# Attention weights of one graph layer: one score maximum for all sources and one exponential per edge, in place of a maximum per target node

### What does this kernel compute?

```python
scores = h_src @ a_s + h_tgt @ a_t            # one score per edge
mx = maximum(segment_max(scores, tgt), -1e9)  # maximum over the edges of one target
ex = exp(scores - mx[tgt])
se = segment_sum(ex, tgt)
agg = segment_sum(h_src * (ex / (se[tgt] + 1e-10))[:, None], tgt)
h_combined = h + agg
...
logits = tokens @ router_w.T                  # top 2 of 8 experts
out = tokens + sum_e combine[:, e] * (gelu(tokens @ w1[e] + b1[e]) @ w2[e] + b2[e])
```

### Which lines change?

The scores of all sources are also kept in `hs_all` while the table of rows is written. Before the second layer's loop, in the block that builds the mixer's matrix, VectorE and TensorE find the one maximum over all sources and put it, negated and raised by 40, in every partition. In the loop ScalarE takes one exponential of 18 scores per partition for each tile instead of 18 of 125, VectorE multiplies the 0/1 table by it, and `maxima`, `shift`, `turn_max` and `shift_row` are gone with their four kinds of TensorE and VectorE steps. The exponential now waits for the gathered rows itself. If the scores spread over more than 104, or an end of either kind of score is beyond 4e8, `flag` is set and the slow path is taken. `ball_scale` now stands ahead of `edge_weights(j + 2, 0)`, and the first `mixer` stands ahead of the first sums.

```diff
+                    dve.tensor_tensor(hs_all[:, bass.ds(p * 2, 2)], ext[:, :, 1], smp[:, 3, :], ALU.mult)\
+                        .then_inc(b_h, 1)
                     dve.tensor_tensor(hrow[:, :, 0:D], tmpp[:, :, :], col(smp[:, 3, :], D), ALU.mult).then_inc(b_h, 1)
...
                 dve.memset(ctxs, 0.0).then_inc(m_copied, 1)
+                e = [0]
+
+                def e_step(ins):
+                    e[0] += 1
+                    ins.then_inc(m_ends, 1)
+                    dve.wait_ge(m_ends, e[0])
+
+                e_step(dve.tensor_reduce(ends[:, 0:1], hs_all[:, :], AX, ALU.max))
+                e_step(dve.tensor_scalar(opp[:, :], hs_all[:, :], -1.0, None, ALU.mult))
+                e_step(dve.tensor_reduce(ends[:, 1:2], opp[:, :], AX, ALU.max))
+                e_step(dve.tensor_scalar(opp[:, :], ht_all[:, :], -1.0, None, ALU.mult))
+                e_step(dve.tensor_reduce(ends[:, 2:3], opp[:, :], AX, ALU.max))
...
+                dve.wait_ge(m_turned, 1)
+                e_step(dve.tensor_reduce(end3[:, 3:4], ps[7][0:3, 0:T], AX, ALU.max))
+                e_step(dve.tensor_scalar(end3[:, 0:3], ident[0:3, 0:3], end3[:, 3:4], None, ALU.mult))
                 body(0)
                 with dve.Fori(1, PAIRS // M_SLOTS) as i:
                     body(i)
+                dve.wait_ge(m_turned, 2)
+
+                e_step(dve.tensor_copy(gx[:, 0:3], ps[7][:, P:P + 3]))
+                e_step(dve.tensor_scalar(gx[:, 3:4], gx[:, 0:1], -1.0, LIFT, ALU.mult, ALU.add))
+                e_step(dve.tensor_tensor(gx[:, 4:5], gx[:, 0:1], gx[:, 1:2], ALU.add))
+                e_step(dve.tensor_scalar(gx[:, 4:5], gx[:, 4:5], SPREAD, None, ALU.is_gt))
+                e_step(dve.tensor_scalar(gx[:, 1:3], gx[:, 1:3], 4e8, None, ALU.is_gt))
+                e_step(dve.tensor_tensor(gx[:, 4:5], gx[:, 4:5], gx[:, 1:2], ALU.max))
+                e_step(dve.tensor_tensor(gx[:, 4:5], gx[:, 4:5], gx[:, 2:3], ALU.max))
+                e_step(dve.tensor_scalar(gx[:, 5:6], gx[:, 4:5], -1.0, 1.0, ALU.mult, ALU.add))
+                e_step(dve.tensor_scalar(relw[:, :], relw[:, :], gx[:, 5:6], gx[:, 4:5], ALU.mult, ALU.subtract))
+                e_step(dve.tensor_copy(gx[0:1, 6:7], flag[:, :]))
+                e_step(dve.tensor_tensor(gx[0:1, 6:7], gx[0:1, 6:7], gx[0:1, 4:5], ALU.max))
+                e_step(dve.tensor_copy(flag[:, :], gx[0:1, 6:7]))
                 dve.wait_ge(m_ctx, PAIRS)
                 dve.reciprocal(fl[:, 2:3], ps[2][:, 0:1]).then_inc(m_copied, 1)
...
+                pe.wait_ge(m_ends, 5)
+                pe.transpose(ps[7][0:3, 0:T], ends[:, :], ident[0:T, 0:T]).then_inc(m_turned, 1)
+                pe.wait_ge(m_ends, 7)
+                pe.matmul(ps[7][:, P:P + 3], ones[0:3, :], end3[:, 0:3], start=True, stop=True).then_inc(m_turned, 1)
...
-                def turn_max(i, u):
-                    t = 2 * i + u
-                    wait(pe, c_vm, t + 1)
-                    wait(pe, c_E, CH * t)
-                    pe.transpose(ps[3][0:T, 0:P], vm[:, u, :], ident[:, :]).then_inc(c_vT, 1)
-
-                def shift_row(i, u):
-
-                    wait(pe, c_dg, 2 * i + u + 1)
-                    pe.matmul(ps[3][:, P:P + T], ones[0:T, :], dg[:, u, :], start=True, stop=True).then_inc(c_row, 1)
-
                 def weighted_sums(i, u):
...
                         last.then_inc(c_Y, 1)
-                        if e == 0 and ahead:
-                            turn_max(j + 2, 0)
                         if e + 2 < EX:
                             hidden(j, e + 2)
                         if e == 0 and front:
                             mixer(j + 1)
-                        if e == 0 and ahead:
-                            shift_row(j + 2, 0)
                         if e == 3 and ahead:
                             weighted_sums(j + 2, 0)
                         if e == 3 and front:
                             turn_x3(j + 1)
                         if e == 4 and front:
                             logits(j + 1)
-                        if e == 4 and ahead:
-                            turn_max(j + 2, 1)
-                        if e == 5 and ahead:
-                            shift_row(j + 2, 1)
-
-                turn_max(0, 0)
-                shift_row(0, 0)
-                turn_max(0, 1)
+
+                mixer(0)
                 weighted_sums(0, 0)
-                shift_row(0, 1)
                 weighted_sums(0, 1)
-                mixer(0)
                 turn_x3(0)
-                turn_max(1, 0)
-                shift_row(1, 0)
                 logits(0)
                 weighted_sums(1, 0)
-                turn_max(1, 1)
-                shift_row(1, 1)
                 pe.wait_ge(load_experts1, 64)
                 pipeline(pe, body)
 
...
                     t = 2 * i + u
-                    wait(act, c_row, t + 1)
-                    wait(act, c_vm, t + 1)
-                    for c in range(CH):
-                        act.activation(big[:, u, c, :], ps[3][:, P:P + T], ACT.Exp,
-                                       bias=ring[:, u, c, D + 1:D + 2]).then_inc(c_E, 1)
+                    wait(act, c_rows[u], 16 * CH * (i + 1))
+                    wait(act, c_P, t - 1)
+                    act.activation(hk[:, u, :], ring[:, u, :, D + 1], ACT.Exp, bias=gx[:, 3:4]).then_inc(c_E, 1)
 
                 def tanh(i):
...
-                def maxima(i, u):
-
-                    t = i * 2 + u
-                    wait(dve, c_rows[u], 16 * CH * (i + 1))
-                    dve.tensor_scalar(hk[:, u, :], ring[:, u, :, D + 1], hbound[:, 0:1], None, ALU.add)\
-                        .then_inc(c_hk, 1)
-                    wait(dve, c_hk, t + 1)
-                    wait(dve, c_hot, t + 1)
-                    wait(dve, c_agg, t - 1)
-                    dve.tensor_tensor(big[:, u, :, :], hot[:, u, :, :], col(hk[:, u, :], T), ALU.mult)\
-                        .then_inc(c_V, 1)
-                    wait(dve, c_V, t + 1)
-                    wait(dve, c_vT, t - 1)
-                    dve.tensor_reduce(vm[:, u, :], big[:, u, :, :].rearrange("p c d -> p d c"), AX, ALU.max)\
-                        .then_inc(c_vm, 1)
-
-                def shift(i, u):
-
-                    t = i * 2 + u
-                    step = steps(c_chain, 4 * t)
-                    ht = ht_all[:, bass.ds(t, 1)]
-                    m, s = sm[:, 0, u:u + 1], sm[:, 1, u:u + 1]
-                    wait(dve, c_vT, t + 1)
-                    step(dve.tensor_reduce(m, ps[3][0:T, 0:P], AX, ALU.max))
-                    step(dve.tensor_scalar(s, m, nbound[0:T, 0:1], ht, ALU.add, ALU.add))
-                    step(dve.tensor_scalar(s, s, -1e9, ht, ALU.max, ALU.subtract))
-
-                    step(dve.scalar_tensor_tensor(s, m, 0.0, s, ALU.is_gt, ALU.mult))
-                    wait(dve, c_row, t - 1)
-                    dve.tensor_scalar(dg[:, u, :], ident[0:T, 0:T], s, -1.0, ALU.mult, ALU.mult).then_inc(c_dg, 1)
-
                 def edge_weights(i, u):
                     t = i * 2 + u
-                    wait(dve, c_E, CH * (t + 1))
-                    dve.scalar_tensor_tensor(big[:, u, :, :], big[:, u, :, :], FAR, hot[:, u, :, :],
-                                             ALU.min, ALU.mult).then_inc(c_P, 1)
+                    wait(dve, c_hot, t + 1)
+                    wait(dve, c_E, t + 1)
+                    wait(dve, c_agg, t - 1)
+                    dve.tensor_tensor(big[:, u, :, :], hot[:, u, :, :], col(hk[:, u, :], T), ALU.mult).then_inc(c_P, 1)
 
                 def combine(i):
 
@@ -2118,7 +2097,7 @@
                     dve.tensor_tensor(tmp[:, :, :], xin[:, :, :], mid(bias1[:, :], 2), ALU.add).then_inc(c_xb, 1)
                     for u in range(2):
                         wait(dve, c_agg, 2 * i + u + 1)
-                        dve.tensor_scalar(sm[:, 5, u:u + 1], ps[u][0:T, D:D + 1], 1e-10, None, ALU.add).then_inc(c_se, 1)
+                        dve.tensor_scalar(sm[:, 5, u:u + 1], ps[u][0:T, D:D + 1], 1e-37, None, ALU.max).then_inc(c_se, 1)
                     wait(dve, c_se, 3 * i + 2)
                     dve.reciprocal(sm[:, 6, :], sm[:, 5, :]).then_inc(c_se, 1)
                     wait(dve, c_se, 3 * i + 3)
@@ -2238,29 +2217,23 @@
                     add_input(j)
                     if ahead:
                         one_hot(j + 2, 0)
-                        maxima(j + 2, 0)
                     if front:
                         combine(j + 1)
                     add_expert(j, 0)
-                    if ahead:
-                        shift(j + 2, 0)
                     if front:
                         ball_norm(j + 1)
                     add_expert(j, 1)
+                    if front:
+                        ball_scale(j + 1)
                     if ahead:
                         edge_weights(j + 2, 0)
-                    if front:
-                        ball_scale(j + 1)
                     add_expert(j, 2)
                     if front:
```

(30 more changed lines are left out.)

### Where does the old version spend its time?

The page is one execution under the profiler, slowest core; times in us unless marked ns, Lnnn a source line. Parts: engine busy times, 40 slices in busy tenths (PEclk is TensorE's granted clock), DMA queues, the critical chain, the costliest instruction groups (busy, mean ns, idle before and its releaser), DMA issues. The chain is left out here.

```text
span 3741.3 us, 53255 instructions
## 1 busy us (share of the span) xinstructions
PE 3201.7 (86%) x14540; PEld 2607.9 (70%) x14540; DVE 2413.8 (65%) x6254; ACT 1274.6 (34%) x3021; POOL 2120.2 (57%) x2093
## 2 busy tenths in 40 slices
PE   1888379999999999999997657888888888888888
PEld 1444258888888888888886646777777777777777
DVE  2777446565656565656553456787878787878784
ACT  0455023333333333333332123343333333333332
POOL 0222476666666565656530367777777777676760
PEclk7999689999999999999999578999999898989899
DMA  4222333333333333333320323333333333333330
GB/s 141 69 69 71 110 113 102 109 102 107 106 104 108 103 109 100 110 100 111 99 69 25 110 73 101 85 98 90 97 91 97 90 98 91 97 90 95 90 95 9
DMA packets 221505, 349.71 MB, mean 93 GB/s; under 512 B 61646, under 2 KB 163480, under 8 KB 221461
## 3 DMA queue, kind: packets, MB, share of 16 engines
q0 software_dynamic: 86400, 236.97, 22.4%
q1 hardware_dynamic: 135061, 112.22, 10.1%
HBM read 297.80 MB, written 51.25 MB: 93 GB/s over the span
## 5 line engine op out<-in xcount | busy, mean ns | idle before, releaser
L1546 POOL DMA_INDIRECT ring<-htab,idx x900 | 1009.0, 1121 | 267.6 <-issue 267.1
L721 POOL DMA_INDIRECT ring<-xtab,idx x900 | 948.4, 1054 | 270.7 <-issue 270.2
L1250 ACT ACTIVATE h<-ps,bn 128x250 f32<-128x250 f32 x800 | 401.8, 557 | 933.4 <-PE ps L1055 748.9
L1876 PE MATMUL ps<-ring,kT_all 128*125 128x257 f32 x1800 | 437.8, 405 | 48.4 <-DVE kT_all L2111 48.4
L1876 PEld LDWEIGHTS ps<-ring,kT_all 128*125 128x125 f32 x1800 | 360.5, 202 | 121.0 <-DVE kT_all L2111 58.6
L2025 ACT ACTIVATE h<-ps,cols 128x250 f32<-128x250 f32 x400 | 160.7, 468 | 775.4 <-PE ps L1920 774.8
L1939 PE MATMUL ps<-W,h 128*125 128x256 f32 x1600 | 415.7, 409 | 6.1 <-ACT h L2025 6.1
L1920 PE MATMUL ps<-uT,W 128*128 128x250 f32 x1600 | 397.8, 397 | 0.0
L1055 PE MATMUL ps<-h,W 128*128 128x250 f32 x1600 | 372.6, 375 | 18.4 <-ACT h L1250 18.4
L1183 PE MATMUL ps<-Wo,h 128*125 128x256 f32 x1600 | 380.4, 381 | 3.8 <-ACT h L1250 1.2
L1055 PE MATMUL ps<-uT,W 128*128 128x250 f32 x1600 | 379.1, 379 | 1.8 <-ACT h L1250 1.8
(11 more groups left out here) (308 smaller groups left out, 4172.7 us busy)
## 6 DMA issues: line engine op xcount, KB each, us to landing
ring<-xtab,idx POOLq DMA_INDIRECT x900, 2.8
ring<-htab,idx POOLq DMA_INDIRECT x900
htab<-hrow SPq DMA_DIRECT2D x25, 252.0 KB
nslow_d<-zeros SPq DMA_DIRECT2D x25, 250.0 KB
xin<-in_x SPq DMA_DIRECT2D x50, 125.0 KB
xtab<-ring SPq DMA_DIRECT2D x50, 125.0 KB
xnT_d<-xT SPq DMA_DIRECT2D x50, 125.0 KB, 3.6
base<-nslow_d SPq DMA_DIRECT2D x25, 250.0 KB
```

The costliest lines, as they stand in the source:

```text
L721: pool.indirect_dma_start(ring16[:, u, c, 0:2 * D], None, xtab, bass.IndirectOffsetOnAxis(ap=idx[:, u, c:c + 1], axis=0)).then_inc(b_rows[ ...
L1250: act.activation(target[:, m, :], ps[bank][:, m * D:m * D + TP], ACT.Relu, bias=bn[:, layer, 1, 2 * e + m:2 * e + m + 1], scale=bn[:, laye ...
L1546: pool.indirect_dma_start(ring[:, u, c, :], None, htab, bass.IndirectOffsetOnAxis(ap=idx[:, u, c:c + 1], axis=0)).then_inc(c_rows[u], 16)
L1876: last = pe.matmul(ps[u][0:T, 0:D + 1], big[:, u, c, :], ring[:, u, c, 0:D + 1], start=(c == 0), stop=(c == CH - 1))
```

### How long did it take before?

| what | before |
|---|---|
| median time (3 executions) | 3746.93 us |
| span of the profiled execution (it has no separate time beside it; the three timed ones ran 3745.76 to 3752.08 us) | 3741.3 us |
| TensorE matmul busy, whole span | 3201.7 us, 86% |
| VectorE / ScalarE / GpSimd busy | 2413.8 / 1274.6 / 2120.2 us (65 / 34 / 57%) |
| mean granted TensorE clock | 0.924 |
| per-target reduction, L2090 | 50 x 4340 ns, 217.0 us |
| exponentials, L1985 | 900 x 420 ns, 235.6 us |

### What was predicted before the run?

GpSimd's gathers were to bound the loop at 54.5 us a pair, from 61.46. 24 periods x 7.0 us = 168 us; 3746.9 - 168 - 25 (first tiles) + 4 (maxima, flag) = 3558 us, range 3510 to 3625.

### Did it help?

Faster: a run takes 6.2% less time than it did.

The changed kernel took 3511.93 us (median, 3508.91 to 3523.02) beside 3746.35 us for the kernel before: ratio 0.9379, 95% interval 0.9363 to 0.9396. The profiled execution took 3513.85 us, span 3511.7 us, mean granted TensorE clock 0.945 in place of 0.924.

A forecast was written before the change was run, and what follows sets the result against it.

The forecast's parts named there:

- The gathers should become the limit: Second layer's loop: with TensorE down to 51 to 52 us a pair, GpSimd's issuing of gathers sets the period.
- The size of the period, 54.5 us: Second layer's loop: 47 us of gathers plus 7.2 us of product delays, 54.2 us a pair, taken as 54.5.
- The term of two undisturbed gathers: GpSimd in the loop: one tile's gather without the long load takes 23.5 us, or 47 us a pair.
- The term for VectorE's four products, 7.2 us: Loop: four of six VectorE products a pair stay and together cost GpSimd 7.2 us.
- The products stop GpSimd at 1.8 us each: Loop: each 2.50 us VectorE product lengthens a GpSimd load beside it, 2.74 us in place of 0.95.
- TensorE's work, 51 to 52 us left: Loop: TensorE loses the reduction wait and about 2 us of work, leaving 51 to 52 us a pair.
- The ends: 21 us net forecast: Before the loop: about 25 us gained on the first tiles, about 4 us lost to new maxima and flag.
- The exact path: Rival: scores spread over more than 104, so 50 x 50 sweeps run above 53,000 us; slower in all 0.03.
- The other rival: Loop: ScalarE's wait for rows holds up the experts, period near 58 us, about 3640 us; slower in all 0.03.
- both waits: Loop before: TensorE's transposes wait 5.8 us a pair for the reduction; GpSimd idles 4.13 + 3.00 us for a buffer.

### Why was the prediction right, and where its sizes were off?

The forecast was 3558 us in a range of 3510 to 3625, and the measured 3512 us lies only 2 us inside its lower end: the mechanism was right, and the gain of 234 us was put at 189.

**The main cause.** The kernel gained 234 us because a pair in the second layer's loop fell from 61.46 to 52.90 us; the loop holds 204 of the 230 us of span between the traces. Before, TensorE took its work in order and stood 7.8 us a pair, mostly at the transposes in front of which VectorE reduced 4.34 us a tile, and ran part of the work behind those waits at half clock (0.66 in the mean over the 10 us from the second one on); GpSimd in turn waited 7.1 us a pair for a buffer. After, no step of that length stands between landed rows and the sums, and the period is what GpSimd needs to issue 36 loads. The reduction's place carries the largest single share: put back in front of the sums it cost 100 us (3611.78 us), put back behind their release 3 us (3515.31 us), which the measurement can't tell from nothing. The 18 exponentials a tile alone cost 23 us (3534.72 us). Both together cost 202 us (3714.26 us), 79 more than the two added: TensorE waited 92.6 us in 700 for the sums, and its work rose from 49.3 to about 52 us a pair at a clock of 0.90. That what one uses up of the room the other no longer has is a reading of these waits; no run shows it apart. From the other end, shortening only the reduction in the kernel before gave 86 us and leaving out all but one exponential 37, both with less of TensorE's work at the lower clock (about 51 and 52 us a pair in place of 53.6). The last 32 of the 234 us (the product in front of the reduction, the transposes and shift rows, the moved `ball_scale` and `mixer`, the start) were not tried apart.

**"The gathers should become the limit": right.** After, GpSimd's index copies have no idle time before them, and one load less in each gather took 54 us off (2.4 us a pair for two loads of 1.25), where TensorE, 93% busy, would have allowed nothing if it were the limit.

**The size of the period, 54.5 us: 1.6 too high, and this is most of the difference between 3558 and 3512.** The term of two undisturbed gathers was taken as 47 us from a gather of 25.25 us less one long load. That gather still held an index copy of 0.58 us, which takes 0.20 beside no VectorE product, and a load of 1.12 instead of 0.95. The undisturbed gather is 22.9 us, so 45.8 a pair. The term for VectorE's four products, 7.2 us, measured 7.1 (52.9 - 45.8). The last 0.3 us was rounding up. 24 x 1.6 = 38 of the 46 us; the ends, below, are 4 more.

**The products stop GpSimd at 1.8 us each: right for four, not additive.** With one 0/1 table left out of the loop the pair fell by 1.1 us (26 us in all), not 1.8: the three products left cost 2.0 us each.

**TensorE's work, 51 to 52 us left, "less if the clock rises": it rose.** 49.3 us of work a pair at a mean clock of 0.97 instead of 0.92. It did not matter for the time, since GpSimd's 52.9 us is longer, but it is the second sum, only 3.6 us below.

**The ends: 21 us net forecast, 25.4 measured, in other places.** The start gained 12.4 us with the new maxima and flag steps included, and the end another 13.0 us, which was not forecast. How the end's share divides was not tested.

**The rivals named.** The exact path, which would have taken above 53,000 us, did not run. The other rival was that ScalarE's new wait for the rows would hold up the experts and keep the period near 58 us. ScalarE does wait for rows, 75.8 us in 700, and TensorE 26.5 us (2.0 a pair) behind it, but this fits into the 3.6 us a pair that TensorE has to spare.

**What the prediction did not have** is what set the period before. It named both waits, GpSimd's for a buffer and TensorE's for the reduction, and left open which one ruled. The chain of waits ran through the gather, which suggested the buffer's round trip; but a load less in each gather of the kernel before gave 10 us in place of about 30, and in the steady loop nothing (61.43 beside 61.44 us a pair). The gather gave its 1.25 us back. TensorE got to its wait earlier, waited 4.83 instead of 3.46 us, and did the next eight matmuls in 3.31 us instead of 1.88, so that its way to the sums took 16.26 us instead of 15.00. The length of TensorE's stretch in that round trip is not fixed, and what sets it stays open.

### What carries over to other kernels?

Before pricing a step at its length, find out whose queue waits for it in order. The same 4.34 us reduction cost 100 us in front of the sums and 3 us, within the measurement's width, one line later, while VectorE did equal work. Where several engines are near the limit, write down each one's own sum for a period (here GpSimd 52.9, TensorE 49.3 us): the nearer they are, the less room there is. One engine's idle time is not room for the other, and two steps can cost far more together (202 us) than one by one (23 and 100). An engine's work in a period is not fixed either: with the same matmuls TensorE's took from 51 to 53.6 us, as its waits moved. Take an undisturbed duration from a row that is undisturbed, not by subtracting one known disturbance from a disturbed stretch.

### What the hardware did that was not expected

**A shorter transfer moved the half-clock work.** With one load less in each gather of the kernel before, the wait at TensorE grew from 3.46 to 4.83 us and the granted clock over the next 5.3 us was 0.68, against 1.00; the mean for the whole run rose all the same (0.931 against 0.924), where the second tile's sums took 8.08 us in place of 9.47. So it is the place of the slow work that counted: now it lay on the way from landed rows to the first tile's sums. The length of a wait does not decide it alone: with the reduction put back in front of the sums, waits of 5.52 us at the same place in two pairs were followed by sums of 11.05 and 9.48 us, where 8.0 is the undisturbed time, and the changed kernel has eight matmuls at 3.44 us behind a wait of only 2.74 us. The Trainium skill, TensorE: Matmul & The Clock Gate, "What's actually happening", says that a gate passes either half or all of the clock depending on how busy TensorE has been; the traces agree in the two levels, 0.50 and 1.00, and in that idle time goes before the lower one.

**GpSimd's loads end 0.82 us after a VectorE product that they overlap.** In the changed kernel one product ran from 2819.29 to 2821.79 us and the load beside it ended at 2822.61; another ended at 2831.16 and its load at 2831.97. From 2600 to 3100 us all 38 of VectorE's products of 2.50 us had a load that ended 0.81 to 0.83 us after them. The undisturbed load takes 0.95 us. The reduction of 4.34 us does not do this: from 3000.88 us on in the kernel before, the loads beside it came every 1.25 us as elsewhere. The Trainium skill, SBUF — State Buffer, "SBUF: two separate sides", describes a port pair that VectorE and GpSimd share under an exclusive lock, and says that a VectorE operation in a 2-port mode keeps GpSimd from writing its descriptors; for one with two SBUF inputs it gives the lock only against a GpSimd operation that reads SBUF. In the trace the products with two inputs hold the loads up and the reduction with one does not; which of the page's two cases this is, no run here shows. The page gives the end of such a block as VectorE's end plus about 115 ns; here the load's recorded end comes 0.82 us after it.
